# Expert part: row transfers moved from chunks to tiles, slot map inverted on chip

## Chip, cores and metric

The kernel runs on one core of a Trainium2 chip. The metric is the device time of one execution in microseconds. Before the change it is 2411.02 us, the median of three runs (2408.59 to 2417.02).

## What is computed

The reference is a small vision tower of two layers. 64 images become 37 tokens each, 2368 tokens of 192 values. Layer 0 is a Mamba block and a mixture of experts; layer 1 is a bidirectional Mamba block and a small tree of nodes. The change touches the mixture of experts alone:

```
logits = xf @ router_w.T                      # 2368 x 8
top_logits, top_idx = top_k(logits, 2)
top_w = softmax(top_logits)
for e in range(8):
    w_e = sum(top_w * (top_idx == e))
    h = silu(xf @ Wg[e].T) * (xf @ Wu[e].T)   # 768 wide
    out = out + h @ Wd[e].T * w_e[:, None]
```

Each token goes to two of eight experts. The kernel computes only these two, so it has to bring tokens of one expert together.

## The kernel before

`build` runs four phases with a barrier between them: `ratio_phase` (tokens, Mamba of layer 0, norm, router logits), `expert_phase`, `mix_phase` and `tree_phase`. Inside a phase each engine has its own program; they meet by semaphores, and an engine's instructions run in the order written. The order is by hand: there is no planner.

A chunk is 8 images, 296 tokens (`CT`), and there are 8 (`CHUNKS`). A chunk is cut in 4 groups of 74 tokens (`TP`), so token-major tiles have 74 partitions, and 32 groups (`GROUPS`) hold all tokens. Each of the 4736 pairs of a token and an expert gets a slot; slots are ordered by expert, and each expert's slots begin on a multiple of 128. That makes 44 tiles (`TILES`) of 128 slots (`SLOTS`), each tile for one expert.

`expert_phase` (line 1623) has three stages, each a block of its own, with a barrier between them:

1. `scatter_stage` (line 1650). VectorE finds both experts of each token, their softmax shares, and by counting (two matmuls, lines 1855 and 1856) each pair's slot (line 1811). Meanwhile SP loads the eight experts' weights (line 1713) and, chunk by chunk, the normed tokens `z_scratch` (feature-major, line 1709). TensorE turns a chunk token-major (line 1846), ScalarE copies it to `zt` (line 1825), and GpSimd scatters it: 8 indirect transfers a chunk of 74 rows of 768 bytes each, into `z_slots` in HBM (line 1742), 64 in all. Unused slots must hold zeros; a plain transfer in the ratio phase clears all of `z_slots` (line 1000).
2. `tile_stage` (line 1863). For each tile SP loads 128 rows (line 1908) into one of two buffers `zx`; TensorE transposes them (`z_t`, line 1951), multiplies with gate and up weights in two halves (`gate_up`, line 1961), ScalarE applies silu (line 2014), VectorE multiplies (line 2032), TensorE transposes the product (`hid_t`, line 1970) and multiplies with the down weights (`down`, line 1978); VectorE copies the result out (`y_c`, line 2043), and SP stores it to `y_slots` (line 1912). TensorE's order within tile k is written at lines 1982 to 1997: `gate_up(k, 0)`, `z_t(k+1)`, `hid_t(k-1, 1)`, `gate_up(k, 1)`, `down(k-1)`, `hid_t(k, 0)`. SP's order is a load, a store, a load, a store, with the load that follows the store of tile k being that of tile k+4.
3. `gather_stage` (line 2080). Per chunk, GpSimd fetches both result rows of each token by 8 indirect transfers of 74 rows (line 2114), 64 in all; VectorE multiplies them with the shares (line 2127) and adds them (line 2130), TensorE turns the sum feature-major (line 2144), VectorE adds it to the residual stream `h_all` (line 2133).

Of the kernel before, what the change touches and what calls it, by code (L numbers as in the profile page):

```python
# [9 lines left out]
F32 = mybir.dt.float32  # L10
# [806 lines left out]
def ratio_phase(nc, t, h_all, logits_all, ident, mean_w, eps_ln, one):  # L817
    LOGITS = EXPERTS
    UNITS = CHUNKS
    with ExitStack() as ctx:  # L820
# [15 lines left out]
        zero_row = sb("zero_row", [SLOTS, D], F32)  # L836
# [125 lines left out]
        def _(sp):  # L962
# [660 lines left out]
def expert_phase(nc, t, h_all, route_all, ident):  # L1623

    with ExitStack() as ctx:
        def sb(name, shape, dt):  # L1630
            return ctx.enter_context(nc.sbuf_tensor(f"b_{name}", shape, dt))

        def sem(name):
            return ctx.enter_context(nc.semaphore(f"b_{name}"))

        share = [sb(f"share{i}", [TP, GROUPS], F32) for i in range(2)]
        slots = sb("slots", [TP, GROUPS * 2], U32)
        tile_expert = sb("tile_expert", [1, TILES], I32)
        with (
            nc.sbuf_tensor("b_w_gate", [DP, EXPERTS, DH, HID], F32) as w_gate,  # L1640
            nc.sbuf_tensor("b_w_up", [DP, EXPERTS, DH, HID], F32) as w_up,
            nc.sbuf_tensor("b_w_down", [128, EXPERTS, HK, D], F32) as w_down,
        ):
            s_w = sem("s_w")
            scatter_stage(nc, t, route_all, ident, share, slots, tile_expert, w_gate, w_up, w_down, s_w)
            tile_stage(nc, t, ident, tile_expert, w_gate, w_up, w_down, s_w)
        gather_stage(nc, t, h_all, ident, share, slots)


def scatter_stage(nc, t, route_all, ident, share, slots, tile_expert, w_gate, w_up, w_down, s_w):  # L1650

    with ExitStack() as ctx:
# [20 lines left out]
        steps_t = sb("steps", [TP, TILES], F32)  # L1673
# [13 lines left out]
        idx = [sb(f"idx{i}", [TP, TG * 2], U32) for i in range(2)]  # L1687
        ps_zt = [pb(f"ps_zt{i}", [128, 2, BANK], F32) for i in range(2)]
        ps_rank = pb("ps_rank", [128, BANK], F32)
        ps_tot = pb("ps_tot", [128, BANK], F32)  # L1690

# [8 lines left out]
        s_idx = sem("s_idx")  # L1700
        s_issue = sem("s_issue")
        s_scat = [sem(f"s_scat{i}") for i in range(2)]
        block = ctx.enter_context(nc.Block())
        SCAT = 16 * TG * 2

        @block.sync
        def _(sp):
            def load_z(c, i):
                sp.dma_start(zc[i][:, :, :], t["z_scratch"][:, :, bass.ds(c * CT, CT)]).then_inc(s_zc[i], 16)

            def load_w(e):
# [3 lines left out]
            load_z(0, 0)  # L1715
            load_z(1, 1)
            sp.dma_start(below[:, :], t["below"]).then_inc(s_const, 16)
            sp.dma_start(steps_t[:, :], t["steps"]).then_inc(s_const, 16)
            for c in range(CHUNKS):
                load_w(c)  # L1720
                if c + 2 < CHUNKS:
                    sp.wait_ge(s_tr, c + 1)
                    load_z(c + 2, c % 2)

        @block.gpsimd
        def _(pool):
# [4 lines left out]
            pool.wait_ge(s_r, SLOT_STEPS)  # L1731

            def chunk(c, half, i):
                since(pool, s_scat[i], half * SCAT)
                g.tensor_copy(idx[i][:, :], slots[:, bass.ds(c * TG * 2, TG * 2)]).then_inc(s_idx, 1)
                pool.wait_ge(s_idx, c + 1)
                pool.wait_ge(s_zt, c + 1)
                pool.sem_inc(s_issue, 1)
                for q in range(TG):
                    for k in range(2):  # L1740
                        at = q * 2 + k
                        pool.indirect_dma_start(t["z_slots"], bass.IndirectOffsetOnAxis(idx[i][:, at:at + 1], 0),
                                                zt[i][:, q, :], None).then_inc(s_scat[i], 16)

            chunks_in_pairs(pool, chunk)
            for i in range(2):
                pool.wait_ge(s_scat[i], CHUNKS // 2 * SCAT)

        @block.vector
        def _(dve):  # L1750
# [36 lines left out]
            step(v_.reciprocal(share[0][:, :], den[:, :]))  # L1787
            step(tt(share[1][:, :], share[0][:, :], ex[:, :], ALU.mult))

            dve.wait_ge(s_const, 32)  # L1790
# [20 lines left out]
            step(v_.tensor_copy(slots[:, :], slot_f[:, :, :].rearrange("p g k -> p (g k)")))  # L1811
            assert done[0] == SLOT_STEPS

            step(tt(past[:, :, :], steps_t[0:1, :].unsqueeze(2).broadcast_to([1, TILES, EXPERTS]),
                    ends[0:1, :].unsqueeze(1).broadcast_to([1, TILES, EXPERTS]), ALU.is_ge))
            step(v_.tensor_reduce(which[:, :], past[:, :, :], AX_X, ALU.add))
            step(v_.tensor_scalar(tile_expert[:, :], which[:, :], float(EXPERTS - 1), None, ALU.min))

        @block.scalar
        def _(act):  # L1820
            a = nc.scalar.activation

            def rows(c, i):
                act.wait_ge(s_tr, c + 1)
                a(zt[i][:, :, :].rearrange("p (b q) d -> p b (q d)", b=2), ps_zt[i][0:TP, :, 0:TG // 2 * D],
                  ACT.Copy).then_inc(s_zt, 1)

            rows(0, 0)
            rows(1, 1)
            act.wait_ge(s_r, HIT_STEPS + 1)  # L1830
            a(ex[:, :], gap[:, :], ACT.Exp).then_inc(s_ex, 1)
            with act.Fori(1, CHUNKS // 2) as cp:
                for i in range(2):
                    act.wait_ge(s_scat[i], cp * SCAT)
                    rows(cp * 2 + i, i)

        @block.tensor
        def _(pe):
            mm = nc.tensor.matmul

            def rows(c, half, i):
                pe.wait_ge(s_zc[i], half * 16 + 16)
                for q in range(TG):
                    for m_ in range(DH):
                        at = (q % 2) * D + m_ * DP
                        m = nc.tensor.transpose(ps_zt[i][0:TP, q // 2, at:at + DP], zc[i][:, m_, q * TP:(q + 1) * TP],
# [3 lines left out]
            rows(0, 0, 0)  # L1850
            rows(1, 0, 1)
            pe.wait_ge(s_const, 32)
# [4 lines left out]
            with pe.Fori(1, CHUNKS // 2) as cp:  # L1857
                for i in range(2):
                    pe.wait_ge(s_zt, cp * 2 + i - 1)
                    rows(cp * 2 + i, cp, i)  # L1860


def tile_stage(nc, t, ident, tile_expert, w_gate, w_up, w_down, s_w):

    with ExitStack() as ctx:
# [36 lines left out]
        def slot_rows(ap, k):  # L1902
            return ap[bass.ds(k * SLOTS, SLOTS), :]

        @block.sync
        def _(sp):
            def load(k, i):
                sp.dma_start(zx[i][:, :], slot_rows(t["z_slots"], k)).then_inc(s_x[i], 16)

            def store(k, i):  # L1910
                sp.wait_ge(s_yc, k + 1)
                sp.dma_start(slot_rows(t["y_slots"], k), y[i][:, :]).then_inc(s_st[i], 16)

            def next_load(k, i):
                sp.wait_ge(s_z, k + 1)
                load(k + 2, i)

            load(0, 0)
            load(1, 1)
            next_load(0, 0)  # L1920
            with sp.Fori(0, PAIRS - 2) as p:
                next_load(p * 2 + 1, 1)
                store(p * 2, 0)
                next_load(p * 2 + 2, 0)
                store(p * 2 + 1, 1)
            next_load(TILES - 3, 1)
            for k in range(TILES - 4, TILES):
                store(k, k % 2)
            for i in range(2):
                sp.wait_ge(s_st[i], PAIRS * 16)  # L1930
# [95 lines left out]
        def _(dve):  # L2026
# [53 lines left out]
def gather_stage(nc, t, h_all, ident, share, slots):  # L2080

    with ExitStack() as ctx:  # L2082
# [6 lines left out]
        idx = [sb(f"idx{i}", [TP, TG * 2], U32) for i in range(2)]  # L2089
        got = [[sb(f"got{i}_{k}", [TP, TG, D], F32) for k in range(2)] for i in range(2)]  # L2090
        mix = [sb(f"mix{i}", [TP, TG, D], F32) for i in range(2)]
        ps_m = [ctx.enter_context(nc.psum_tensor(f"g_ps_m{i}", [128, DH, BANK], F32)) for i in range(2)]
        s_idx = sem("s_idx")
        s_issue = sem("s_issue")
        s_got = [sem(f"s_got{i}") for i in range(2)]
        s_scaled = sem("s_scaled")
# [4 lines left out]
        GOT = 16 * TG * 2  # L2101

        @block.gpsimd
        def _(pool):
            def chunk(c, half, i):
                since(pool, s_mix, c - 1)
                since(pool, s_got[i], half * GOT)
                nc.gpsimd.tensor_copy(idx[i][:, :], slots[:, bass.ds(c * TG * 2, TG * 2)]).then_inc(s_idx, 1)  # L2108
                pool.wait_ge(s_idx, c + 1)
                pool.sem_inc(s_issue, 1)  # L2110
                for q in range(TG):
                    for k in range(2):
                        at = q * 2 + k
                        pool.indirect_dma_start(got[i][k][:, q, :], None, t["y_slots"],
                                                bass.IndirectOffsetOnAxis(idx[i][:, at:at + 1], 0)).then_inc(s_got[i], 16)

            chunks_in_pairs(pool, chunk)

        @block.vector
        def _(dve):  # L2120
            v_ = nc.vector

            def chunk(c, half, i):
# [262 lines left out]
```

## Time and profile before

| | us |
|---|---|
| median of 3 runs | 2411.02 |
| profiled execution, its own time | 2409.96 |
| its span, first to last instruction | 2407.9 |
| ratio phase, to about | 777 |
| scatter stage | 777 to 917.4 |
| tile stage | 917.4 to 1278.6 |
| gather stage | 1278.6 to 1404.1 |
| mix and tree phases | 1404.1 to 2407.9 |

Over the span TensorE is busy for 1760.5 us (73%), VectorE 1533.3 (64%), GpSimd 1491.8 (62%), ScalarE 1164.1 (48%). These shares are means over stages with different limits, so they are to be read by stage. The granted clock of TensorE has two levels, written 1.00 (2.4 GHz) and 0.50 (1.2 GHz). "DMA share" is the mean busy share of the core's 16 transfer engines: one engine busy all the time is 0.0625, two are 0.125. The profile's names for an engine's sequencer are SPq, POOLq and so on.

### The profile page before, as it was taken

How to read it: one execution, taken by the hardware profiler on the slowest of the kernel's cores; microseconds unless marked ns; L12 is line 12 of the kernel's file. 1: busy time of each engine (PE TensorE's matmuls, PEld its weight loads, DVE VectorE, ACT ScalarE, POOL GpSimd, SP SyncE). 2: the span in 40 equal slices, each digit the busy share in tenths (PEclk: the TensorE clock that was granted, in tenths of full speed). 3: DMA queues.
4: the chain of work that ended last, by engine and by line, in shares of the span. 5: the costliest groups of instructions: out<-in, count | busy, mean ns of one | idle time of the engine just before them, and what ended most of it. 6: DMA issues, size and time to landing. Idle time of an engine off the chain costs nothing. (4 is left out here: it accounts for less than half of the span.)

```text
span 2407.9 us, 22591 instructions
## 1 busy us (share of the span) xinstructions
PE 1760.5 (73%) x6372; PEld 1109.3 (46%) x6373; DVE 1533.3 (64%) x1477; ACT 1164.1 (48%) x2482; POOL 1491.8 (62%) x783
## 2 busy tenths in 40 slices
PE   6677766766856107999992037988989899989876
PEld 4444434433423104777771025555555555555533
DVE  1278777877786101233231224999999999898994
ACT  0388768677764001111110005766666666666640
POOL 0377767677774671000005725999999998999990
PEclk9779878877877558999996557989999999999986
DMA  3412021111210920000001112322223222222201
GB/s 133 168 51 80 33 79 58 56 65 51 85 34 24 242 68 25 25 26 23 26 22 28 32 46 85 111 86 97 81 87 106 81 81 81 81 87 99 103 36 31
DMA packets 74581, 169.35 MB, mean 70 GB/s; under 512 B 21627, under 2 KB 43260, under 8 KB 74524
## 3 DMA queue, kind: packets, MB, share of 16 engines
q1 hardware_dynamic: 58140, 161.12, 20.4%
q0 software_dynamic: 16384, 7.55, 1.6%
q8 instruction: 26, 0.43, 0.1%
q14 instruction: 31, 0.25, 0.0%
HBM read 151.53 MB, written 16.83 MB: 70 GB/s over the span
## 5 line engine op out<-in xcount | busy, mean ns | idle before, releaser
L379 POOL TENSOR_TENSOR c_val<-c_dx,c_rows 128x888 f32<-128x888 f32 x256 | 538.8, 2133 | 3.3 <-POOL c_dx L369 3.0
L451 PE MATMUL c_ps_y<-c_val,ident 128*128 128x444 f32 x1024 | 427.0, 564 | 22.3 <-DVE c_val L761 20.1
L756 DVE TENSOR_TENSOR_SCAN c_dec<-c_dec,c_val 128x888 f32<-128x888 f32 x192 | 385.0, 2005 | 57.1 <-ACT c_dec L678 49.1
L1530 DVE TENSOR_TENSOR_SCAN a_dec<-a_dec,a_val 128x888 f32<-128x888 f32 x128 | 257.4, 2011 | 88.4 <-ACT a_dec L1375 79.3
L451 PEld LDWEIGHTS c_ps_y<-c_val,ident 128*128 128x128 f32 x1024 | 200.6, 200 | 207.4 <-issue 162.2
L1050 POOL TENSOR_TENSOR a_val<-a_dx,a_rows 128x888 f32<-128x888 f32 x128 | 263.6, 2068 | 34.7 <-PE a_ps_y L1113 34.1
L1113 PE MATMUL a_ps_y<-a_val,a_half_id 128*128 128x444 f32 x512 | 245.2, 625 | 52.8 <-DVE a_val L1542 37.0
L2032 DVE TENSOR_TENSOR e_hid<-e_act_g,e_ps_gu 128x384 f32<-128x384 f32 x88 | 48.8, 554 | 332.7 <-ACT e_act_g L2014 330.2
L1055 POOL TENSOR_TENSOR a_val<-a_val,a_rows 128x888 f32<-128x888 f32 x80 | 177.4, 2217 | 125.8 <-DVE a_val L1537 124.3
L1375 ACT ACTIVATE a_dec<-a_delta,a_m_a 128x288 f32<-128x288 f32 x384 | 172.0, 490 | 146.0 <-DVE a_dec L1454 144.4
L2108 POOL COPY g_idx<-b_slots 74x8 uint32 (+1 forms) x8 | 1.6, 204 | 366.3 <-ACTq L2082 366.3
L384 POOL TENSOR_TENSOR c_val<-c_val,c_rows 128x888 f32<-128x888 f32 x64 | 182.9, 2857 | 61.8 <-DVE c_val L756 59.8
L1387 ACT ACTIVATE a_ratio<-a_suffix,a_shift,a_half_a 128x296 f32<-128x296 f32 x384 | 212.9, 620 | 0.0
L761 DVE TENSOR_TENSOR c_val<-c_dec,c_rows 128x888 f32<-128x888 f32 x192 | 207.8, 1082 | 6.6
L1113 PEld LDWEIGHTS a_ps_y<-a_val,a_half_id 128*128 128x128 f32 x512 | 110.6, 221 | 164.5 <-issue 85.2
L2014 ACT ACTIVATE e_act_g<-e_ps_gu 128x384 f32<-128x384 f32 x88 | 43.2, 491 | 294.3 <-PE e_ps_gu L1961 294.3
L756 DVE TENSOR_TENSOR_SCAN c_val<-c_side,c_val 128x888 f32<-128x888 f32 x64 | 170.2, 2699 | 0.0
L1961 PE MATMUL e_ps_gu<-b_w_gate,e_zxt 96*128 x352 | 129.6, 490 | 0.6 <-ACT e_zxt L2009 0.6
L1961 PE MATMUL e_ps_gu<-b_w_up,e_zxt 96*128 x352 | 129.1, 490 | 0.0
L678 ACT ACTIVATE c_dec<-c_delta,c_mf_a 128x288 f32<-128x288 f32 x288 | 128.4, 487 | 0.0
L678 ACT ACTIVATE c_dec<-c_delta,c_mb_a 128x288 f32<-128x288 f32 x288 | 128.3, 487 | 0.0
L675 ACT ACTIVATE c_dec<-c_zeros 128x24 f32<-128x24 f32 x192 | 36.3, 189 | 172.8 <-DVE c_val L761 165.3
(258 smaller groups left out, 3090.1 us busy)
## 6 DMA issues: line engine op xcount, KB each, us to landing
c_rows<-rows SPq DMA_DIRECT2D x128, 592.0 KB, 5.0
a_rows<-rows SPq DMA_DIRECT2D x64, 592.0 KB, 4.0
a_ratio<-in_x SPq DMA_DIRECT2D x8, 864.0 KB, 4.5
b_w_gate<-in_w_gate SPq DMA_DIRECT2D x8, 576.0 KB, 11.2
b_w_up<-in_w_up SPq DMA_DIRECT2D x8, 576.0 KB, 12.6
b_w_down<-in_w_down SPq DMA_DIRECT2D x8, 576.0 KB, 14.0
z_slots<-a_zero_row SPq DMA_DIRECT2D x1, 4224.0 KB, 22.7
e_zx<-z_slots SPq DMA_DIRECT2D x44, 96.0 KB, 1.9
```

Source lines behind the costliest of these rows:

```text
L379: g.tensor_tensor(val[n % VALS][:, :, :], dx[x.buf][:, :, :], row(n, 0), ALU.mult).then_inc(s_val, 1)
L384: g.tensor_tensor(v, v, row(n, 1), ALU.mult).then_inc(s_cpool, 1)
L451: m = mm(ps_y[:, h, 0:YB], ident[:, :], v[:, h * YB:(h + 1) * YB], start=lead, stop=last)
L678: m = a(d[:, j * CI:(j + 1) * CI, rest], imgs(delta[x.buf][:, j, :])[:, :, rest], ACT.Exp, scale=x.b.a[:, at:at + 1])
L756: v_.tensor_tensor_scan(out, d, v, 0.0, ALU.mult, ALU.add).then_inc(s_scan, 1)
L761: v_.tensor_tensor(val[n % VALS][:, :, :], h, row(n, 1), ALU.mult).then_inc(s_cdir, 1)
L1050: g.tensor_tensor(val[n % VALS][:, :, :], dx[:, :, :], row(n, 0), ALU.mult).then_inc(s_val, 1)
L1055: g.tensor_tensor(v, v, row(n, 1), ALU.mult).then_inc(s_cpool, 1)
L1113: m = mm(ps_y[:, h, 0:YB], half_id[:, :], v[:, h * YB:(h + 1) * YB], start=lead, stop=last)
L1387: m = a(imgs(r[:, j * CT:(j + 1) * CT]), suffix[x % 2][:, j, :, 1:SEQ1], ACT.Tanh, scale=half_a[:, at:at + 1], bias=shift[:, :])
L1530: v_.tensor_tensor_scan(d, d, flat(val[n % VALS][:, :, :]), 0.0, ALU.mult, ALU.add).then_inc(s_scan, 1)
L1961: m = mm(ps_gu[h][:, g_, 0:HH], zxt[i][:, kk, :], w[:, bass.ds(e, 1), kk, h * HH:(h + 1) * HH].rearrange("p a n -> p (a n)"), start=(kk == ...
```

## The change

- `scatter_stage` becomes `route_stage`. GpSimd scatters nothing there. ScalarE's queue loads the chunks and, once they are turned, stores each chunk by one plain transfer into `z_rows`, in token order. Its loads and stores are no longer on SP's queue, which has only four constants and the weights.
- The map from pair to slot is inverted: for each of 128 x 44 slots the kernel now finds the pair in it. Slot number is split into row and tile. For 8 parts of 8 pair columns, VectorE builds one-hot rows (74 x 8 x 128) and one-hot tiles multiplied with the pair's number and with its share (74 x 8 x 88), and 8 matmuls a part accumulate their products in one PSUM tile. Six small operations then make `target` (row in `y_rows`), `source` (token, or a row of zeros) and `weight`.
- In the tile stage GpSimd fetches a tile's 128 token rows by one indirect transfer and scatters the 128 result rows by another, 88 in all. SP does nothing there. `y_c` multiplies with the weight.
- In the gather stage SP loads both result rows of all tokens of a chunk by one plain transfer, into one of four buffers; VectorE adds them; the next chunk's add stands ahead of the residual add in its order.
- The clear of `z_slots` in the ratio phase becomes one row of 768 bytes.

The core of the diff:

```diff
-                    sp.dma_start(t["z_slots"].rearrange("(k s) d -> s k d", s=SLOTS),
-                                 zero_row[:, :].unsqueeze(1).broadcast_to([SLOTS, TILES, D])).then_inc(s_clear, 16)
+                    sp.dma_start(t["z_rows"][TOKENS:, :], zero_row[0:1, :]).then_inc(s_clear, 16)
...
+            for tile, name in ((below, "below"), (steps_t, "steps"), (codes, "codes"), (spare, "spare")):
+                sp.dma_start(tile[...], t[name]).then_inc(s_const, 16)
+            for e in range(EXPERTS):
                 for tile, dram in ((w_gate, t["w_gate"]), (w_up, t["w_up"]), (w_down, t["w_down"])):
                     sp.dma_start(tile[:, e, :, :], dram[e]).then_inc(s_w, 16)
...
+            for i in range(PARTS):
+                if i > 1:
+                    dve.wait_ge(s_map, i - 1)
+                of = is_tile[i % 2]
+                step(tt(of[:, :, 0:TILES], spread(tile_f, i, TILES), steps_b(TILES), ALU.is_equal))
+                step(tt(of[:, :, TILES:], of[:, :, 0:TILES], spread(share_of, i, TILES), ALU.mult))
+                step(tt(of[:, :, 0:TILES], of[:, :, 0:TILES], spread(code_of, i, TILES), ALU.mult))
+                tt(is_row[i % 2][:, :, :], spread(row_f, i, SLOTS), steps_b(SLOTS), ALU.is_equal).then_inc(s_hot, 1)
...
+            def rows(c):                                    # on ScalarE
                 act.wait_ge(s_tr, c + 1)
+                if c > 1:
+                    act.wait_ge(s_zr[c % 2], c // 2 * 16)
+                a(zt[c % 2][:, :, :].rearrange("p (b q) d -> p b (q d)", b=2), ps_zt[c % 2][0:TP, :, 0:TG // 2 * D],
                   ACT.Copy).then_inc(s_zt, 1)
+                if c + 2 < CHUNKS:
+                    load_z(c + 2)
+                act.wait_ge(s_zt, c + 1)
+                act.dma_start(t["z_rows"][c * CT:(c + 1) * CT, :].rearrange("(q p) d -> p q d", p=TP),
+                              zt[c % 2][:, :, :]).then_inc(s_zr[c % 2], 16)
...
+            def place(i):                                   # on TensorE
+                pe.wait_ge(s_hot, i + 1)
+                for n in range(PART):
+                    m = mm(ps_map[:, 0:2 * TILES], is_row[i % 2][:, n, :], is_tile[i % 2][:, n, :],
+                           start=(i == 0 and n == 0), stop=(i == PARTS - 1 and n == PART - 1))
+                m.then_inc(s_map, 1)
...
+            rows(2)
+            rows(3)
+            for i in range(PARTS):
+                place(i)
+                if i % 2 == 0 and 4 + i // 2 < CHUNKS:
+                    rows(4 + i // 2)
...
+        @block.gpsimd                                       # tile stage
+        def _(pool):
+            def fetch(k):
+                if k > 1:
+                    pool.wait_ge(s_z, k - 1)
+                pool.indirect_dma_start(zx[k % 2][:, :], None, t["z_rows"],
+                                        bass.IndirectOffsetOnAxis(source[:, k:k + 1], 0)).then_inc(s_x[k % 2], 16)
+
+            def spread(k):
+                pool.wait_ge(s_yc, k + 1)
+                pool.indirect_dma_start(t["y_rows"], bass.IndirectOffsetOnAxis(target[:, k:k + 1], 0),
+                                        y[k % 2][:, :], None).then_inc(s_st[k % 2], 16)
+
+            fetch(0)
+            fetch(1)
+            for k in range(TILES):
+                if k + 2 < TILES:
+                    fetch(k + 2)
+                spread(k)
...
-                v_.tensor_copy(y[i][:, :], ps_y[:, 0:D]).then_inc(s_yc, 1)
+                v_.tensor_scalar(y[i][:, :], ps_y[:, 0:D], weight[:, bass.ds(k, 1)], None, ALU.mult).then_inc(s_yc, 1)
...
+            for c in range(CHUNKS):                         # gather stage, on SP
+                if c >= GOT:
+                    sp.wait_ge(s_mix, c - GOT + 1)
+                sp.dma_start(got[c % GOT][:, :, :, :],
+                             t["y_rows"][2 * c * CT:2 * (c + 1) * CT, :].rearrange("(q p k) d -> p q k d", p=TP, k=2)
+                             ).then_inc(s_got[c % GOT], 16)
...
+            both(0)                                         # on VectorE
+            for c in range(CHUNKS):
+                if c + 1 < CHUNKS:
+                    both(c + 1)
+                add(c)
```

## Rows read from the trace of the kernel before

**Rows 1.** Stages: start:end, length, busy PE PEld DVE ACT POOL, clock, DMA share, GB/s.

```profile
777.00:917.40 140.40, 13.68 (x68) 10.22 (x68) 13.18 (x37) 6.57 (x9) 89.08 (x81) 0.50 0.59 141
917.40:1278.60 361.20, 355.08 (x1584) 255.56 (x1584) 105.75 (x220) 56.35 (x133) 0.00 (x0) 0.99 0.08 24
1278.60:1404.10 125.50, 9.75 (x64) 7.78 (x64) 28.36 (x32) 0.00 (x0) 91.84 (x73) 0.51 0.15 30
```

**Rows 2.** The indirect transfers by line: durations in ns, then time to landing.

```profile
L1742 POOL DMA_INDIRECT z_slots<-s_zt,s_idx x64: 1347/1351/1559, 794.5 to 911.0; - x64
DMA to landing us min/median/max: 3.9/4.4/12.7
...
L2114 POOL DMA_INDIRECT g_got<-y_slots,g_idx x64: 1347/1352/1997, 1279.9 to 1394.0; - x64
```

**Rows 3.** Timeline, scatter stage to the tile stage's end: start, length, engine, work.

```profile
792.81 0.51 DVE L1814 TENSOR_TENSOR s_past<-s_steps,s_ends 1x352 f32<-1x352 f32 x1
909.32 1.35 POOL L1742 DMA_INDIRECT z_slots<-s_zt,s_idx  x1 [0.30 <-issue]
919.58 0.63 PE L1951 MATMUL e_ps_z<-ident,e_zx 128*96 128x128 f32 x2 [58.21 <-DMA e_zx<-z_slots]
920.77 2.92 PE L1961 MATMUL e_ps_gu<-b_w_gate,e_zxt 96*128 x4 [0.56 <-ACT e_zxt L2009]
...
1276.13 0.36 DVE L2043 COPY e_y<-e_ps_y 128x192 f32<-128x192 f32 x1 [2.39 <-PE e_ps_y L1978]
```

**Rows 4.** Timeline of one tile in the steady state.

```profile
1000.96 0.36 DVE L2043 COPY e_y<-e_ps_y 128x192 f32<-128x192 f32 x1 [0.97 <-PE e_ps_y L1978]
1001.00 1.46 PE L1961 MATMUL e_ps_gu<-b_w_gate,e_zxt 96*128 x4
1003.58 0.38 PE L1951 MATMUL e_ps_z<-ident,e_zx 128*96 128x128 f32 x2
1008.97 0.36 DVE L2043 COPY e_y<-e_ps_y 128x192 f32<-128x192 f32 x1 [0.98 <-PE e_ps_y L1978]
1009.50 0.35 SPq L1912 DMA_DIRECT2D y_slots<-e_y  x1
```

**Rows 5.** Transfers of the page: issues, KB each, median us to landing.

```profile
e_zx<-z_slots SPq DMA_DIRECT2D x44, 96.0 KB, 1.9
```

**Rows 6.** Busy time and clock around two pauses of TensorE in the ratio phase.

```profile
472.00:473.00 1.00, 0.28 (x1) 0.00 (x0) 0.97 (x2) 0.03 (x1) 0.00 (x0) 1.00 0.08 22
484.00:485.00 1.00, 1.00 (x3) 0.60 (x2) 0.97 (x2) 1.00 (x4) 1.00 (x2) 0.50 0.00 0
532.00:533.00 1.00, 0.88 (x4) 0.35 (x2) 1.00 (x2) 1.00 (x3) 1.00 (x1) 1.00 0.76 292
537.00:538.00 1.00, 1.00 (x8) 0.88 (x7) 0.97 (x2) 1.00 (x3) 1.00 (x2) 1.00 0.00 0
```

**Rows 7.** Transfer rates at full engines, and the weight loads' landing.

```profile
95.00:115.00 20.00, 3.02 (x6) 1.57 (x7) 5.57 (x5) 11.66 (x19) 14.45 (x7) 0.50 1.05 387
797.00:832.00 35.00, 2.96 (x16) 2.32 (x16) 0.00 (x0) 1.32 (x2) 27.55 (x23) 0.50 1.02 245
...
b_w_gate<-in_w_gate SPq DMA_DIRECT2D x8, 576.0 KB, 11.2
b_w_down<-in_w_down SPq DMA_DIRECT2D x8, 576.0 KB, 14.0
```

**Rows 8.** A plain load of 21 rows, alone: packets, and share.

```profile
DMA packets 28, 0.02 MB, mean 3 GB/s; under 512 B 7, under 2 KB 28, under 8 KB 28
...
2371.60:2372.00 0.40, 0.00 (x0) 0.00 (x0) 0.27 (x1) 0.40 (x1) 0.00 (x0) 0.50 0.10 29
2372.00:2372.40 0.40, 0.00 (x0) 0.00 (x0) 0.35 (x1) 0.39 (x2) 0.00 (x0) 0.50 0.04 12
```

**Rows 9.** Share while the last indirect transfer runs, and over the gather stage.

```profile
1395.50:1398.00 2.50, 0.00 (x0) 0.00 (x0) 0.00 (x0) 0.00 (x0) 0.00 (x0) 0.50 0.14 37
...
q0 software_dynamic: 6145, 2.83, 15.3%
```

More of the change, by code:

```diff
@@ L1631, in sb @@
             return ctx.enter_context(nc.sbuf_tensor(f"b_{name}", shape, dt))
[L1633 to L1637, printed above, removed]
         tile_expert = sb("tile_expert", [1, TILES], I32)
+        source = sb("source", [SLOTS, TILES], U32)
+        target = sb("target", [SLOTS, TILES], U32)
+        weight = sb("weight", [SLOTS, TILES], F32)
         with (
@@ L1642, in expert_phase, with route_stage @@
             nc.sbuf_tensor("b_w_down", [128, EXPERTS, HK, D], F32) as w_down,
+            nc.semaphore("b_s_w") as s_w,
         ):
[L1644 to L1650, printed above, removed]
+            route_stage(nc, t, route_all, ident, tile_expert, source, target, weight, w_gate, w_up, w_down, s_w)
+            tile_stage(nc, t, ident, tile_expert, source, target, weight, w_gate, w_up, w_down, s_w)
+        gather_stage(nc, t, h_all, ident)
+def route_stage(nc, t, route_all, ident, tile_expert, source, target, weight, w_gate, w_up, w_down, s_w):
     with ExitStack() as ctx:
@@ L1730, in _ @@
             g.memset(ones[:, :], 1.0).then_inc(s_order, 1)
[L1731 to L1747, printed above, removed]
         @block.vector
@@ L1856, in _, with tile_stage @@
             mm(ps_tot[0:TP, 0:GROUPS * EXPERTS], ones[:, :], rhs, start=True, stop=True).then_inc(s_count, 1)
[L1857 to L1863, printed above, removed]
+            rows(2)
[4 more added lines that the diff above has]
+                    rows(4 + i // 2)
+def tile_stage(nc, t, ident, tile_expert, source, target, weight, w_gate, w_up, w_down, s_w):
     with ExitStack() as ctx:
@@ L1900, in tile_stage @@
         PAIRS = TILES // 2
[L1902 to L1928, printed above, removed]
+        @block.gpsimd
[15 more added lines that the diff above has]
+                spread(k)
             for i in range(2):
-                sp.wait_ge(s_st[i], PAIRS * 16)
+                pool.wait_ge(s_st[i], PAIRS * 16)
         def tiles(eng, tile):
@@ L2077, in chunks_with_last, with gather_stage @@
         chunk(CHUNKS - 2 + i, CHUNKS // 2 - 1, i)
-def gather_stage(nc, t, h_all, ident, share, slots):
+def gather_stage(nc, t, h_all, ident):
     with ExitStack() as ctx:
@@ L2100, in gather_stage, with _ @@
         block = ctx.enter_context(nc.Block())
[L2101 to L2117, printed above, removed]
+        @block.sync
+        def _(sp):
+            for c in range(CHUNKS):
[4 more added lines that the diff above has]
+                             ).then_inc(s_got[c % GOT], 16)
         @block.vector
@@ L2121, in _ @@
             v_ = nc.vector
-            def chunk(c, half, i):
-                dve.wait_ge(s_got[i], half * GOT + GOT)
-                for k in range(2):
-                    w = share[k][:, bass.ds(c * TG, TG)].unsqueeze(2).broadcast_to([TP, TG, D])
-                    v_.tensor_tensor(got[i][k][:, :, :], got[i][k][:, :, :], w, ALU.mult).then_inc(s_scaled, 1)
-                dve.wait_ge(s_scaled, c * 2 + 2)
-                since(dve, s_mt, c - 1)
-                v_.tensor_tensor(mix[i][:, :, :], got[i][0][:, :, :], got[i][1][:, :, :], ALU.add).then_inc(s_mix, 1)
-                dve.wait_ge(s_mt, c + 1)
-                here = h_all[:, :, bass.ds(c * CT, CT)]
-                v_.tensor_tensor(here, here, ps_m[i][0:DP, :, 0:CT], ALU.add).then_inc(s_h, 1)
@@ L2137, in _ @@
+            both(0)
[3 more added lines that the diff above has]
+                add(c)
         @block.tensor
         def _(pe):
-            def chunk(c, half, i):
+            for c in range(CHUNKS):
                 pe.wait_ge(s_mix, c + 1)
-                since(pe, s_h, c - 1)
+                if c > 1:
+                    pe.wait_ge(s_h, c - 1)
                 for q in range(TG):
                     for m_ in range(DH):
-                        m = nc.tensor.transpose(ps_m[i][0:DP, m_, q * TP:(q + 1) * TP],
-                                                mix[i][:, q, m_ * DP:(m_ + 1) * DP], ident[0:TP, 0:TP])
+                        m = nc.tensor.transpose(ps_m[c % 2][0:DP, m_, q * TP:(q + 1) * TP],
+                                                mix[c % 2][:, q, m_ * DP:(m_ + 1) * DP], ident[0:TP, 0:TP])
```

131 lines of the change are left out of this document (80 added, 51 removed).

## Prediction, on record before the result was known

> **What bounds the kernel now.** I read the page, then the busy time by stage, and then the timeline inside the three stages that change. The stage table [rows 1] shows three regimes. Until 917.4 us nothing computes for long: TensorE works 13.68 of 140.40 us and GpSimd 89.08. From 917.4 to 1278.6 TensorE is busy for 355.08 of 361.20 us at a clock of 0.99 (2.4 GHz). Then GpSimd leads again, TensorE 9.75 of 125.50 us. What stands before and behind (0 to 777 us, 1404 us to the end) does the same work after the change.
>
> The first and third stage are paced by the issue of indirect transfers. In each, 64 take 1.35 us of GpSimd apiece [rows 2], with 0.30 us between them (the one at 909.32 [rows 3]): 64 x 1.65 = 106 us of the 140 and of the 125. The first tile's transpose comes at 919.58, after the last landing, a barrier and a load [rows 3].
>
> The tile stage is the opposite. The copy of a tile's result starts at 1000.96 and the next at 1008.97 [rows 4]: a tile costs 8.01 us, and TensorE has no hole in it. Loads and stores are on SP's queue and nobody waits for them: each load is issued well ahead of the transpose that reads it, which belongs to the tile after the next.
>
> **Where the change puts its transfers.** Tile k runs on TensorE as gate/up half 0, transpose z_t(k+1), transposes of hidden half 1 of tile k-1, gate/up half 1, down(k-1), hidden half 0. So down(k-1) ends tile k. The new GpSimd program alternates fetch(k+2) and spread(k). The spread of tile k-1 waits for the copy of down(k-1), at the end of tile k, and fetch(k+2) is queued behind it. But z_t(k+2) is wanted in tile k+1, right after its gate/up half 0: the gate pass starts at 1001.00 and the transpose at 1003.58 in today's rows [rows 4], 2.3 us after the copy's end (1001.32). A second buffer doesn't help, since the fetch isn't late for want of a buffer but for want of its turn on GpSimd. Everything behind z_t in TensorE's order waits with it: hidden transposes, gate/up half 1, down, and so the next copy, the next spread and the next fetch. That is a closed chain, one turn per tile:
>
> - z_t start 1003.58 to the copy's end 1008.97 + 0.36 = 1009.33: 5.75 us [rows 4].
> - Copy's end to the issue behind it: 0.17 us, as for the store at 1009.50 [rows 4].
> - The spread on GpSimd: no row has an indirect transfer of 128 rows. With 74 rows the pitch is 1.65 us; if it grows with rows, x 128/74 = 2.9. I take 1.9, near the row.
> - The fetch, from the start of its record to landing: 4.4 us in the median with 74 rows [rows 2]. The data of 128 rows may spread wider: a plain load of 128 rows lands in 1.9 us, 0.35 of that issue as for the store [rows 4, 5], so 1.35 + 1.55 = 2.9 us at least; at most 4.4 + 1.0 if issue grows with rows. I take 3.5.
> - Landing to TensorE: 0.1 us, an estimate from the hand-over times above.
>
> At full clock: 5.75 + 0.17 + 1.9 + 3.5 + 0.1 = 11.4 us a tile (bounds 10.6 and 14.3). TensorE then idles about 3 us a turn (0.17 + 1.9 + 3.5 + 0.1 = 5.67 from the copy's end to z_t, less some 2.5 that gate/up half 0 still runs). In a pause that began at 472.3 TensorE did next to nothing for 2.5 us; the clock then was 0.50, at 484 still. A like pause from 532.9 left it at 1.00 [rows 6]. At half clock a gate pass takes 2.92 us where it takes 1.46 at full [rows 3, 4], so the 5.4 us of TensorE work in the chain grow by up to 4. I charge one turn in five: +0.8. Period 12.2 us, against 8.01: +4.2. It is paid by z_t(3) to z_t(43), 41 times: **+172 us** (bounds +106 and, at half clock in each turn with slow issue, +420).
>
> **Route stage.** Removed: 64 scatters, 106 us of GpSimd. Added on VectorE: 8 parts of three operations of 352 elements (0.51 us each, as the one that starts right behind the slots at 792.81 [rows 3]) and one of 1024 (x 1024/352 = 1.5): 8 x 3.1 = 25 us, from 797 on, since ScalarE's queue now has four transfers to issue ahead of the Exp that VectorE waits for. TensorE: 64 matmuls in two passes, 128 records; at half clock one of 384 columns takes 2.92/4 = 0.73 us [rows 3], so one of 88 some 0.2: 26 us beside VectorE, with the turns of chunks 4 to 7 between. This would end near 835, and six last small operations hide behind the last row store. Two things last longer. The weights: 24 x 576 KB = 14.2 MB at 245 GB/s with the transfer engines full [rows 7] are 58 us, until about 840. And the row stores, which decide: 74 partitions. A plain transfer of 21 rows left 28 packets, 7 of them the small closing ones [rows 8]: it ran on 7 engines, a divisor of 21. Of 74 that is 2. An indirect one of 74 rows agrees: with the last one under way the share is 0.14 of 16 engines, 2.2 of them, the small closing packets included [rows 9]. If all eight stores use the same two engines, these carry 1.82/2 MB of rows, 0.89 of weights and 0.11 of chunks: 1.9 MB each, at 24.2 GB/s (387/16 [rows 7]) 78 us, at 15.3 (245/16) 123 us. That ends between 857 and 903; I take 885, because the rows' packets take turns with weight packets eight times their size for the first 60 us (about one store done) and the other seven need 148 packets x 43 ns (16 x (0.10 + 0.04) x 0.4 us / 21 rows [rows 8]) = 6.4 us each at most. First z_t: barrier 2 us, fetch 3.5 us: 890.5 instead of 919.58, **-29**. If the engines are spread, the weights end it: 846, -73.
>
> **Gather stage.** Before: from the last copy's end, 1276.49 [rows 3], to the stage's end at 1404.1 [rows 1], 127.6 us. Now: landing of the last spread 3.5, barrier and issue 2, eight loads of 455 KB on 74 partitions, one last chunk's two VectorE operations (28.36/32 = 0.89 each [rows 1]), transposes (9.75/8 = 1.2) and hand-overs: 3.2. On two engines a load takes 455/48.4 = 9.4 us at best, 148 packets x 43 ns x 2 (they are twice as long) = 12.7 at worst; I take 10.5: 3.5 + 2 + 84 + 1.6 (a first landing) + 3.2 = 94, **-33**. Spread over all engines it would be some 27 us, paced by VectorE at 1.9 us a chunk: -100.
>
> That the sixteen stores and loads meet on one pair isn't in a row. What speaks for it is that a plain queue doesn't overtake: of each expert's three weight loads, issued one behind the other, the first lands after 11.2 us and the last after 14.0 [rows 7]. Against it, indirect transfers keep more than two engines' worth busy (0.153 over most of the gather stage [rows 9]). The Trainium skill ("DMA: Bandwidth & Descriptors", section "Why a DMA increments its semaphore by 16 and not by 1") has a rule on just this: the engine count is the largest k up to 16 that divides the slowest dimension of both sides, plain transfers take the lowest-numbered k engines each time, and indirect ones move round. By it the sum is the one with one pair; if its second half failed here, it is the rival below. It speaks against this change, as it is a change to plain transfers of 74 partitions.
>
> **Small edits.** The 4.3 MB clear becomes one row. From 95 to 115 us transfers fill the engines beside it while GpSimd works 14.45 of 20 us [rows 7]; the only wait for the clear is at the phase's end: 0, at best 2 us. The weighting of y on VectorE has the size of the copy it replaces: 0 (0.36 us is in the chain already). The two multiplies a chunk that the gather loses lay beside GpSimd's issues: 0.
>
> **Sum.** -29 + 172 - 33 = +110 us on the profiled execution's 2410.0: 2520, and as that one lies 1 us below the median of 2411.0, the forecast is 2520 us.
>
> **Rivals.** (B) The plain transfers are spread and the fetch is late: 2410 - 73 - 100 + 172 = 2409, no change to speak of; 2343 at the short period. 13%. (C) Faster: the fetch isn't late by much. With the two-engine terms (-62) the change wins when a turn is under 8.0 + 62/41 = 9.5 us; that needs spread and fetch in 3.6 us from copy's end to z_t, where two 74-row issues alone take 3.0. A cheap issue could do it: 2350 to 2400. 7%. (D) The clock falls in every turn, as TensorE pauses in each: 11.4 + 4 = 15.4 us, 41 x 7.4 = 303: 2650. For it the fall at 475, against it that a half-clock turn has no pause left, which lifts the clock again. 17%. (A) The forecast: 63%, with its own range 2450 to 2610.
>
> B straddles no change: with C, faster by over 0.3% (7 us, about what can be told from no change here) is 0.12, same 0.03, slower 0.85. The range leaves out C and the short end of B below and the far part of D above: 2405 to 2640.
>
> **What would show it.** TensorE's busy share in the tile stage down from 98% to two thirds; its longest total wait on the fetch at the zx transposes, 3 us in each of 41 tiles; copies 12 us apart; fetch issued right behind spread. In the route stage, transfer share falling to about 0.13 after 840 while ScalarE waits for row stores; in the gather stage share 0.13 and VectorE waiting some 9 us a chunk. Wrong if copies stay 8 us apart (then 2350 or less), or if the share there is near 1.

## The result, and the profile of the changed kernel

The changed kernel takes 2448.1 us (median of 4 runs, 2438.2 to 2452.6), the kernel before beside it 2409.8: a ratio of 1.0148, 95% interval 1.0109 to 1.0187. It is slower by 38 us. The forecast was 2520, 110 slower; its range held the time. It went the forecast's way by a third of the forecast's size, and nearly the whole error lies in one stage.

The stages of the changed kernel, in the columns of [rows 1] (start:end, length, busy time of the five engines with instruction counts, granted clock, share of the transfer engines, GB/s). I cut them at the first z_t, at the end of the last copy of a tile's result and at SP's first load of the mix phase:

```profile
777.00:889.04 112.04, 40.27 (x196) 38.01 (x197) 37.07 (x78) 6.68 (x9) 2.52 (x11) 0.50 0.65 161
889.04:1346.20 457.16, 368.15 (x1584) 254.51 (x1584) 111.82 (x220) 60.87 (x133) 83.21 (x85) 0.98 0.06 19
1346.20:1437.40 91.20, 9.77 (x64) 7.80 (x64) 13.17 (x16) 0.00 (x0) 0.97 (x1) 0.51 0.11 41
1437.40:2448.20 1010.80, 843.12 (x2912) 514.25 (x2912) 858.15 (x627) 586.95 (x1366) 819.43 (x379) 0.89 0.24 82
```

Before, the same marks stand at 919.58 and 1276.49 [rows 3] and 1404.1 [rows 1].

| profiled execution, us | before | after | difference | forecast |
|---|---|---|---|---|
| to the first z_t | 919.6 | 889.0 | -30.5 | -29 |
| first z_t to the last copy's end | 356.9 | 457.2 | +100.3 | +172 |
| gather | 127.6 | 91.2 | -36.4 | -33 |
| mix and tree phases | 1003.8 | 1010.8 | +7.0 | 0 |
| span | 2407.9 | 2448.2 | +40.3 | +110 |

The last +7.0 isn't the change's: in a second execution of the same kernel (below) that part took 1004.0.

The tile stage first. The timeline of one turn, with what answers to [rows 4]; in brackets the idle time of the engine and what ended it (the POOL line at 1062.15 is a spread, the indirect store of a tile's result rows, the one at 1063.44 a fetch, the indirect load of a tile's token rows):

```profile
1055.93 0.42 PE L1973 MATMUL e_ps_z<-ident,e_zx 128*96 128x128 f32 x2 [1.95 <-DMA e_zx<-z_rows,b_source]
...
1061.38 1.46 PE L1983 MATMUL e_ps_gu<-b_w_gate,e_zxt 96*128 x4
1061.45 0.42 DVE L2065 TENSOR_SCALAR e_y<-e_ps_y,b_weight 128x192 f32<-128x192 f32 x1 [1.07 <-PE e_ps_y L2000]
...
1062.15 0.99 POOL L1942 DMA_INDIRECT y_rows<-e_y,b_target  x1 [7.88 <-DVE e_y L2065]
1062.67 1.45 PE L1983 MATMUL e_ps_gu<-b_w_up,e_zxt 96*128 x4
1063.44 0.97 POOL L1937 DMA_INDIRECT e_zx<-z_rows,b_source  x1 [0.30 <-issue]
...
1066.11 0.42 PE L1973 MATMUL e_ps_z<-ident,e_zx 128*96 128x128 f32 x2 [1.98 <-DMA e_zx<-z_rows,b_source]
```

Read it as the closed chain of the prediction: transpose, the tile's products, copy, spread, fetch, next transpose. TensorE's gate/up half 0 of the next tile runs beside spread and fetch, and then there is nothing left to run. The turn is 10.18 us, TensorE's wait in it 1.95 to 1.98 as the matmul record has it. Over the whole kernel the view of the waits says the same:

```profile
POOL y_rows L1942 <- DVE e_y L2065: 360.8, 44, 15.9
...
PEld e_ps_z L1973 <- DMA e_zx<-z_rows,b_source: 112.3, 41, 3.6
```

GpSimd waits for the copy 44 times and, once the loop runs, for nothing else; the weight load that opens z_t waits for the fetch in 41 tiles, 2.7 us each. Both waits are new. Of the signs that the prediction named, this wait came as said. TensorE's share of the stage fell to 81% (368.15 of 457.16 us) and not to two thirds, and the copies stand 10.2 us apart and not 12.

The route stage, in the timeline of ScalarE, its queue and TensorE, where the scatters of [rows 2] were:

```profile
784.79 0.51 ACTq L1842 DMA_DIRECT2D z_rows<-s_zt  x1
...
786.42 30.67 ACTq L1831 DMA_DIRECT2D s_zc<-z_scratch  x1
817.13 5.45 ACTq L1842 DMA_DIRECT2D z_rows<-s_zt  x1
822.63 0.23 ACT L1850 ACTIVATE s_ex<-s_gap 74x32 f32<-74x32 f32 x1 [35.41 <-issue]
...
845.44 1.50 PE L1867 MATMUL s_ps_zt<-ident,s_zc 96*74 96x96 f32 x8 [48.17 <-DMA s_zc<-z_scratch]
```

Behind the first row store, the issue of a chunk's load takes 30.67 us on ScalarE's queue where the other seven take 0.55 to 1.68, and the second row store behind it 5.45. The Exp is held up by it until 822.63, and TensorE waits 48 us for a chunk. From there TensorE alternates between chunks and parts of the slot map; the last six small operations of the map end at 881.4, the last store is issued at 877.43, and these windows (columns as for the stages) show the transfers behind it:

```profile
876.00:878.00 2.00, 2.00 (x12) 2.00 (x11) 0.00 (x0) 0.81 (x1) 0.00 (x0) 0.50 0.02 6
...
883.00:884.00 1.00, 0.00 (x0) 0.00 (x0) 0.00 (x0) 0.00 (x0) 0.00 (x0) 0.50 0.14 47
884.00:885.00 1.00, 0.00 (x0) 0.00 (x0) 0.00 (x0) 0.00 (x0) 0.00 (x0) 0.50 0.06 18
885.00:886.00 1.00, 0.00 (x0) 0.00 (x0) 0.00 (x0) 0.00 (x0) 0.00 (x0) 0.50 0.00 0
```

A share of 0.14 of 16 engines is 2.2 engines, and it ends at 884.4: the last store is the last thing, 3 us behind the map. But it didn't wait for the store before it. ScalarE's copy of the last chunk waited for TensorE, which turns that chunk behind parts of the map, and the transfers had all but run dry (share 0.02 at 876 to 878):

```profile
876.59 0.81 ACT L1837 ACTIVATE s_zt<-s_ps_zt 74x768 f32<-74x768 f32 x1 [7.29 <-PE s_ps_zt L1867]
```

The gather stage: its queue between 1357 and 1434 (packets, MB, share of 16 engines), where [rows 9] had the indirect ones, and then two of the adds in the timeline:

```profile
q1 hardware_dynamic: 2384, 3.64, 13.1%
```

```profile
1368.60 0.95 DVE L2138 TENSOR_TENSOR g_mix<-g_got 74x768 f32<-74x768 f32 x1 [22.40 <-DMA g_got<-y_rows]
...
1377.94 0.95 DVE L2138 TENSOR_TENSOR g_mix<-g_got 74x768 f32<-74x768 f32 x1 [8.38 <-DMA g_got<-y_rows]
```

13.1% is 2.1 engines. The chunks stand 9.34 us apart, which is 455 KB at 48.7 GB/s, two engines of 24.3. SP's issues of the eight loads (shortest, median and longest in ns) take as long as a load each, from the third on:

```profile
L2126 SPq DMA_DIRECT2D g_got<-y_rows x8: 253/9237/9547, 1356.5 to 1407.6; - x8
```

### The profile page after: what moved, and what is told of

Same layout as the page of the kernel before. It is cut to its first block and busy times, and to the rows that moved or that the text cites. A ratio compares the mean times of both kernels' runs of the same rounds, so it can differ in the third digit from the quotient of the medians.

```text
span 2448.2 us, 22406 instructions
## 1 busy us (share of the span) xinstructions
PE 1795.7 (73%) x6500; PEld 1133.9 (46%) x6501; DVE 1559.0 (64%) x1503; ACT 1168.5 (48%) x2482; POOL 1398.6 (57%) x727
## 5 line engine op out<-in xcount | busy, mean ns | idle before, releaser
L451 PE MATMUL c_ps_y<-c_val,ident 128*128 128x444 f32 x1024 | 424.8, 561 | 22.5 <-DVE c_val L761 20.2
L1942 POOL DMA_INDIRECT y_rows<-e_y,b_target x44 | 43.5, 988 | 360.8 <-DVE e_y L2065 360.8
L756 DVE TENSOR_TENSOR_SCAN c_val<-c_side,c_val 128x888 f32<-128x888 f32 x64 | 181.2, 2870 | 0.0
```

The lines of the kernel that those rows point to most:

```text
L451: m = mm(ps_y[:, h, 0:YB], ident[:, :], v[:, h * YB:(h + 1) * YB], start=lead, stop=last)
L756: v_.tensor_tensor_scan(out, d, v, 0.0, ALU.mult, ALU.add).then_inc(s_scan, 1)
```

## Experiments

All are edits of the changed kernel. The kernel before, run beside each group, took 2407.6 us (after_again, ahead, stores, loads), 2409.7 (all, exp, dose, dose74) and 2406.6 (fill1, fill2, dose64); the ratios are to it.

**after_again.** The changed kernel itself, as their base.

> The changed kernel once more, as the common measure of this call. If the 2448 us hold here: 2438 to 2453, tile copies 10.14 us apart, eight loads of the gather stage 9.4 us apart.

Measured 2446.8 us (ratio 1.0168, 1.0125 to 1.0210), span 2437.7. The tile stage's copies stand 10.31 us apart in the mean (898.7 to 1342.1, 43 turns; before 7.89), mix and tree take 1004.0. Profiles below are compared with this one.

**ahead.** The order of GpSimd alone: the fetch of a tile stands one spread earlier; the buffers are the same two.

```
-            for k in range(TILES):
-                if k + 2 < TILES:
-                    fetch(k + 2)
+            fetch(2)
+            for k in range(TILES):
+                if k + 3 < TILES:
+                    fetch(k + 3)
                 spread(k)
```

> Only GpSimd's order in the tile stage is changed: three fetches ahead of the loop, then fetch(k+3) before spread(k), with the same two buffers. Theory 1 (the fetch waits for its turn behind the spread, which closes a chain of one turn per tile): copies go back to 8.0 us apart, TensorE's 96 us of waiting at the zx transposes goes, and the kernel loses about 41 x 2.13 = 87 us: 2360 us. Rival 2 (an indirect fetch is too slow for a tile by itself, or two buffers are too few): the copies stay near 10 us apart and the time near 2448. Rival 3 (GpSimd's issues beside VectorE's work slow the tile): copies between 8.0 and 10 us apart without waits at zx.

Measured 2337.1 us, ratio 0.9702 (0.9662 to 0.9741): the changed kernel becomes 3% faster than the one before. The stage in the busy view, from first z_t to the last copy, beside [rows 1]:

```profile
883.90:1241.50 357.60, 355.73 (x1584) 255.83 (x1584) 108.18 (x220) 56.41 (x133) 83.42 (x85) 0.99 0.08 24
```

Length and TensorE's work are those of before (356.9 and 355.08), with 83.42 us of GpSimd beside them that cost nothing. Copies stand 7.89 us apart. So the whole +100 was the fetch's place in the queue, neither the indirect transfers nor a want of buffers. The stage gave back 104 us and the medians differ by 110, more than the 87 I expected.

**stores.** The row stores in two pieces, 64 and 10 partitions.

```
-                act.dma_start(t["z_rows"][c * CT:(c + 1) * CT, :].rearrange("(q p) d -> p q d", p=TP),
-                              zt[c % 2][:, :, :]).then_inc(s_zr[c % 2], 16)
+                to = t["z_rows"][c * CT:(c + 1) * CT, :].rearrange("(q p) d -> p q d", p=TP)
+                for lo, hi in ((0, 64), (64, TP)):
+                    act.dma_start(to[lo:hi], zt[c % 2][lo:hi, :, :]).then_inc(s_zr[c % 2], 16)
```

> Only the row stores of the route stage are changed: each goes as two transfers, of 64 and of 10 partitions, instead of one of 74. Theory 1 (74 partitions put a transfer on two of sixteen engines, and ScalarE's queue then holds back its own issues, its Exp and the chunk loads): no issue of 30 us, the Exp near 790 instead of 822.6, first zx transpose near 850 instead of 889, bound by the weights' end near 842; 2448 - 38 = 2410. Rival (the weights' 14.2 MB or the map's 8 x 8 matmuls of 3.5 us a part set the end of the route stage): first transpose stays between 875 and 889, 2435 to 2448.

Measured 2426.7 us (1.0073, 1.0041 to 1.0106), 20 less. From the first chunk's turn on TensorE to the first z_t it is 84.4 us (784.0 to 868.4) against 103.0 (778.4 to 881.4). No issue on ScalarE's queue exceeds 1.5 us, and the Exp comes at 790.02. Half of the expected gain is missing; the waits of this stretch (engine, line, releaser: us in total, times, longest) say why:

```profile
ACT s_zt L1837 <- DMA z_rows<-s_zt: 58.2, 5, 17.1
...
PE s_ps_zt L1868 <- DMA s_zc<-z_scratch: 44.2, 7, 11.3
```

Chunk loads and row stores still wait in turn, because until about 849 the 16 engines are full, mostly with weights, and ScalarE copies a chunk only every 12 us (807.34, 819.31, 832.54, 844.84). The map then ends at 864.2 and decides, no longer the store, which is down by 863.

**loads.** The same cut, 64 and 10 partitions, in the gather stage's loads.

> Only the eight loads of the gather stage are changed: each as two transfers, of 64 and of 10 partitions. Theory 1 (two of sixteen engines at 24.3 GB/s each pace the stage at 9.4 us a chunk): the stage falls from 91 to about 25 us, then paced by VectorE and TensorE at some 2 us a chunk: 2448 - 65 = 2383. Rival (reads of 1536 bytes from HBM are slow however many engines carry them, or the loads wait for something else): the stage stays above 70 us.

Measured 2399.4 us (0.9966, 0.9935 to 0.9998), 47 less. The stage:

```profile
1340.60:1376.00 35.40, 9.78 (x64) 7.80 (x64) 13.23 (x17) 0.00 (x0) 1.00 (x2) 0.54 0.53 106
```

From the last copy's end to the mix phase it is 35.4 us against 91.2, with chunks 2.4 us apart. While the loads run their queue fills 94.6% of the 16 engines, where it was 13.1%. The stage gained 56 and the medians show 47; runs of this kernel spread from 2380 to 2415, more than those of *ahead*, and I haven't traced where.

**all.** The three edits together.

> The three earlier edits together: fetches one tile earlier, row stores and gather loads in pieces of 64 and 10 partitions. If the three costs are separate places of one path, the gains add: the profiled spans gave 102, 8 and 60 us against the changed kernel's second execution of 2437.7, so 2437.7 - 170 = 2268 for the span, 2265 to 2290 for the median. Rival, the costs overlap (what one edit frees, another wait takes): 2300 or more.

Measured 2257.4 us, ratio 0.9380 (0.9355 to 0.9405), span 2252.6. Stage by stage against after_again: first z_t 858.9 for 881.4 (-22.5), copies 339.2 us from first to last for 443.4 (-104.2), last copy to the mix phase 35.4 for 91.6 (-56.2), mix and tree -2.9. The three costs lay one behind the other and add.

**exp.** ScalarE does the Exp ahead of the first two chunks of rows.

```
-            rows(0)
-            rows(1)
             act.wait_ge(s_r, HIT_STEPS + 1)
             a(ex[:, :], gap[:, :], ACT.Exp).then_inc(s_ex, 1)
+            rows(0)
+            rows(1)
```

> ScalarE does its Exp ahead of the first two chunks of rows and not behind them; nothing else differs. Theory one, the prediction's small print (the late Exp is hidden): VectorE's shares come 38 us earlier, but TensorE still waits for the chunks whose loads sit in ScalarE's blocked queue, and the first zx transpose stays near 889: no change, 2440 to 2450. Theory two, the map of slots ended the route stage because the Exp came late: the one-hot parts start near 795 beside the row stores, the first zx transpose moves to 870 or earlier and the time falls by 15 to 20 us, 2425 to 2432.

Measured 2450.3 us (1.0184, 1.0150 to 1.0217), no change. The Exp runs at 784.95 and not at 822.63, and ScalarE's queue blocks all the same, in the timeline:

```profile
787.14 30.10 ACTq L1831 DMA_DIRECT2D s_zc<-z_scratch  x1
817.28 4.81 ACTq L1842 DMA_DIRECT2D z_rows<-s_zt  x1
```

The map's parts begin at 844.9, behind the late chunk, and the first z_t comes at 887.2, 104.3 us after the first chunk's turn (103.0 without the edit). The late Exp was a symptom.

**dose.** An added fetch of 128 rows into a tile of its own, ahead of each fetch; nothing reads it.

> Adds work that no result needs: ahead of each fetch GpSimd issues the same fetch once more, into a tile of its own. Closed chain of one GpSimd turn a tile: each added issue is 0.99 us and 0.30 us of gap, the copies stand 11.6 us apart and not 10.3, and 41 turns make +53 us: near 2500. Rival, GpSimd has slack and the period is set by the landing or by TensorE: no change, 2447. If the added packets also delay the wanted fetch, more than 2500.

Measured 2571.6 us (1.0689, 1.0653 to 1.0724): 125 more, where a closed chain gives 53 and slack gives 0. The chain has no slack, but another cost joined. Copies stand 13.40 us apart, 3.1 more than before the dose, of which the added issue is 1.28 (0.97 and a gap of 0.30). The granted clock between 950 and 1300 us is 0.82. In after_again, with the columns of the stage table, it was:

```profile
950.00:1300.00 350.00, 278.00 (x1214) 193.06 (x1213) 86.22 (x170) 45.85 (x101) 66.75 (x68) 0.99 0.07 19
```

**fill1 and fill2.** The same delay without a transfer: GpSimd fills a scratch tile ahead of each fetch, of 128x600 or of 128x1300.

```
+                pool.memset(zd[:, :], 0.0).then_inc(s_d, 1)
                 pool.indirect_dma_start(zx[k % 2][:, :], None, t["z_rows"],
```

> No transfer is added: ahead of each fetch GpSimd fills a scratch tile of 128x600 with zeros, 0.5 us by the kernel's own fills. TensorE's pause ahead of z_t grows by as much, from 2.6 us to about 3.2. If the loop is a closed chain and the clock stays, copies stand 10.9 us apart and the time is 2447 + 25 = 2472. If the clock falls as soon as the pause is longer than in the changed kernel, granted clock near 0.8 and some 12 us a tile: 2515.

> The same with 128x1300, about 1.1 us: the added issue of the earlier run without its packets. If that run's excess (3.1 us a tile for an issue of 1.29) was the clock, this one shows granted clock near 0.8 too and copies about 12.5 us apart, 2540. If the excess was the packets of the added transfer in the way of the wanted one, the clock stays at 1.0 and copies stand 11.4 apart: 2493.

Measured 2543.0 (1.0549, 1.0501 to 1.0597) and 2546.5 us (1.0575, 1.0535 to 1.0615). No packets are added, and the fetch lands after 2.7 us as before. So the later fetch brings an excess by the clock alone; that all of *dose*'s excess is the clock is not shown, as its copies stand 0.75 us further apart than those of *fill2*, whose fill delays the fetch 0.2 us less. The same stretch of *fill1*, and then its z_t transposes in the timeline:

```profile
950.00:1300.00 350.00, 281.58 (x960) 187.56 (x958) 68.19 (x134) 36.41 (x80) 69.59 (x81) 0.79 0.05 15
```

```profile
998.73 0.42 PE L1978 MATMUL e_ps_z<-ident,e_zx 128*96 128x128 f32 x2 [2.50 <-DMA e_zx<-z_rows,b_source]
1009.41 0.43 PE L1978 MATMUL e_ps_z<-ident,e_zx 128*96 128x128 f32 x2 [2.48 <-DMA e_zx<-z_rows,b_source]
1020.10 0.42 PE L1978 MATMUL e_ps_z<-ident,e_zx 128*96 128x128 f32 x2 [2.49 <-DMA e_zx<-z_rows,b_source]
1032.52 0.66 PE L1978 MATMUL e_ps_z<-ident,e_zx 128*96 128x128 f32 x2 [2.53 <-DMA e_zx<-z_rows,b_source]
...
1060.10 0.66 PE L1978 MATMUL e_ps_z<-ident,e_zx 128*96 128x128 f32 x2 [2.50 <-DMA e_zx<-z_rows,b_source]
1073.72 0.66 PE L1978 MATMUL e_ps_z<-ident,e_zx 128*96 128x128 f32 x2 [2.50 <-DMA e_zx<-z_rows,b_source]
```

Two turns of 10.68 us: the changed kernel's 10.18 and the 0.5 by which the fill moves the fetch. They are the closed chain at full clock. Then come turns of 13.6, with the transpose at 0.66 where it was 0.42. TensorE waits 2.5 us in both kinds. A slow turn isn't at half clock throughout. Two gate passes of the one that begins at 1060.10, half 1 and then half 0 of the next tile:

```profile
1061.19 2.77 PE L1988 MATMUL e_ps_gu<-b_w_gate,e_zxt 96*128 x4
1068.47 1.46 PE L1988 MATMUL e_ps_gu<-b_w_gate,e_zxt 96*128 x4
```

The granted clock is 0.50 from 1060 to 1066 and 1.00 from 1066 to 1072. Transposes and gate/up half 1 run at half clock behind the pause; down and the next half 0 run at full clock, and half 0 is as short beside spread and fetch as in a fast turn. So the pause is as long as before, and the next turn (at 1073.72) is slow again. Half a microsecond more of pause costs 2.5 us a tile in the mean (12.78 between copies). A fill of 1.20 us costs no more than one of 0.62 (12.65 between copies, clock 0.86 in the same stretch); why fewer of its turns fall is open.

**dose74 and dose64.** *dose* with an added fetch of 74 and of 64 rows.

> The same with an added fetch of 74 rows in place of 128. If an issue costs by its kind or its row count not being a multiple of 16, the added record is 1.35 us as in the kernel before: copies 11.9 us apart, 2512. If it costs by the number of rows, the record is shorter than 0.99 us: copies 11.3 to 11.6 apart, 2490. If one issue costs the same whatever its rows in this program, 2500 as in the one with 128.

> The run with the added fetch of 74 rows again, with 64. If 74 was dear because it is no multiple of 16, the record of 64 rows is 0.97 us or shorter and the time at or under that of the run with 128, 2571. If dear is whatever is under 128 rows, the record is 1.3 us or more: 2600 and above.

Measured 2621.9 us (1.0889, 1.0844 to 1.0934) and 2567.7 (1.0659, 1.0607 to 1.0712), two runs each. The groups of the added fetch on GpSimd in *dose64*, then in *dose74* and in *dose* (operation, count, busy time and mean ns, idle before):

```profile
L1941 POOL DMA_INDIRECT e_zd<-z_rows,b_source x44 | 40.8, 928 | 121.0 <-SPq L1895 107.5 <-issue 12.5 <-DMA e_zd<-z_rows,b_source 1.1
```

```profile
L1941 POOL DMA_INDIRECT e_zd<-z_rows,b_source x44 | 60.5, 1375 | 125.5 <-SPq L1895 107.4 <-issue 13.7 <-DMA e_zd<-z_rows,b_source 4.5
```

```profile
L1941 POOL DMA_INDIRECT e_zd<-z_rows,b_source x44 | 42.9, 976 | 119.4 <-SPq L1895 105.6 <-issue 12.5 <-DMA e_zd<-z_rows,b_source 1.3
```

0.93 us for 64 rows, 1.38 for 74, 0.98 for 128. The wanted fetch behind the 74 rows lands after 3.3 us, behind the others after 2.6 to 2.7.

## Why the prediction was wrong in size and right in sign

**The step that failed** is the period of the closed chain, 12.2 us a turn, in "Where the change puts its transfers". The chain is there, turn by turn: *ahead* takes it away and the stage is the old one again. Its terms were mis-sized, spread and fetch together by 1.54 us a turn and the clock by 0.76:

| term of a turn, us | forecast | measured |
|---|---|---|
| z_t to the copy's end | 5.75 | 5.94 |
| copy's end to the spread | 0.17 | 0.28 |
| spread | 1.9 | 1.29 |
| fetch to z_t, hand-over included | 3.6 | 2.67 |
| clock | 0.8 | 0.04 |
| turn | 12.2 | 10.22 |

The measured terms are from the timeline above; 0.04 is what the mean turn (906.1 to 1345.8, 43 turns) has over the one shown. 10.22 - 7.89 = 2.33 us, 43 times, is the +100.3. The forecast had 4.2, 41 times. The mean turn even lies under the lower bound of 10.6, since both ends of that bound leaned on a price for 74 rows as the floor of a price for 128.

- **Issue and landing.** I took the row of 74 partitions [rows 2] as the nearest, and let the price grow with rows. It doesn't: in *dose74* an issue of 74 rows takes 1.38 us and one of 128 in the same program 0.96, and in *dose64* one of 64 takes 0.93. This is 1.54 us a turn of spread and fetch, 66 us over the stage.
- **Clock.** I charged one turn in five. At the real pause hardly any turn falls: clock 0.98 over the stage. But a pause of half a microsecond more brings it, with nearly 3 us in each turn that falls. Had issue and landing been as dear as I took them, the clock would likely have cost more than I charged: *dose* has the turn that I forecast at full clock (10.18 + 1.28 = 11.46, forecast 11.4), and it took 2572 us, not 2520. Rival D was priced at 17% for a mechanism that sat 0.5 us away, and my reason against it (a turn at half clock has no pause left) fails in *fill1*: the clock does rise again, but within the slow turn and before gate/up half 0, so the wait is the same 2.5 us and the next turn is slow too.
- **The rivals.** C, faster at a turn under 9.5 us, came nearer than A's sum suggests: it allowed 3.6 us from the copy's end to z_t, and 0.28 + 1.29 + 2.67 = 4.24 were taken. B's 2409 lies nearer to the result than the forecast, but its premise, spread plain transfers, didn't hold (2.1 engines), and its tile term was the forecast's: errors that cancel.

**Route stage**: -29 forecast, -30.5 measured, and the last store does end it. The stores went much as forecast: one is down by 844 (forecast: about one in the first 60 us), and ScalarE waits for the next three 5.5 to 6.0 us apart (forecast 6.4 each at most). That the size is hit within 2 us is in part luck, as the last two chunks waited for TensorE and not for the stores. And two things on the way were otherwise. I had the slot map end near 835, hidden; it ended at 881.4, since ScalarE's blocked queue held chunk 3 until 845 and the parts stand behind that chunk in TensorE's order. The cover was 3 us and not 50. And for spread stores I had given a first z_t at 846, 44 earlier; *stores* gained 20, because chunks, rows and weights share full engines, and then the map, which I had hidden, ends the stage.

**Gather stage**: -33 forecast, -36.4 measured. A load takes 9.34 us (forecast 10.5; 9.4 at best). The last copy's end to the first load took 10.3 us where I had 5.5. The two misses partly cancel: 8 us less in seven spacings, 5 more ahead of the first load. The last spread's packets end before 1349, and until 1356.54 no engine has a record and no row moves; *after_again*, *ahead*, *stores*, *loads* and *all* have the same ten microseconds from the last spread's start. What fills them stays open.

**Two engines.** The share of 0.14 and 13.1%, and the disappearance of both in the pieces of 64 and 10 partitions, bear out what the prediction took for plain transfers of 74. By the Trainium skill ("DMA: Bandwidth & Descriptors", section "Why a DMA increments its semaphore by 16 and not by 1") a piece of 64 uses 16 engines and one of 10 uses 10, while one of 74 uses 2; the trace agrees, with 94.6% of the engines busy against 13.1%. With its second half, that such transfers take the same engines each time, the trace agrees in the rate: eight loads in a row hold 48.7 GB/s, though the next is issued before the last has landed (the third from 1360.72, the first add at 1368.60). It isn't shown apart from a queue that would serve one load after another, as the trace doesn't name a packet's engine.

**Small edits** were put at 0: the ratio phase ends within 0.5 us of before, and VectorE's weighting takes 0.42 for 0.36 us, which is in the chain above.

## What to carry over

When a queue alternates between a transfer that ends an item and one that feeds a later item, write down who is behind whom for one full turn: here one step of order was worth 110 us, with the same buffers and the same bytes. Count the partitions of each plain transfer and ask how many engines divide them; cutting 74 into 64 and 10 was worth 20 us in one stage and 47 in another, and the three edits together turned 1.5% slower into 6.2% faster. And price a pause of TensorE by what the clock does just beyond it: a loop that idles two microseconds a turn at full clock may stand half a microsecond from a turn a quarter longer.

## What the runs showed of the hardware beyond that

- An indirect transfer's issue on GpSimd doesn't follow the number of rows: 0.93 us for 64, 1.38 for 74, 0.98 for 128 rows of 768 bytes. Why 74 is dear was not isolated; 64 and 128 are multiples of 16, which fits.
- An issue on a hardware queue can block its engine: 30.67 us for a chunk load with one two-engine store of 227 KB in front, at full transfer engines. With the stores cut in two pieces, no more than 1.5 us, though the bytes and the weights beside them are the same. Full engines aren't needed for it: SP's issues of the two-engine gather loads take 9.2 us in the median at a share of 13.1%, and in pieces 0.56.
- The granted clock has an edge in a periodic loop: 0.99 with a 2.7 us wait of the weight loads in each turn of 10.3, 0.79 with 3.15 us in turns that begin at 10.7 (82.0 us in 26 waits between 950 and 1300). In a slow turn of the latter the clock was 0.50 for the first six microseconds and 1.00 for the next six, and TensorE's pause kept its 2.5 us.
